# Hybrid block (grouped-norm conv attention, axial attention, routed experts) on one Trainium2 core: a new order of positions in the tiles, x kept from its first load on two queues, and three small edits in attention, axial scores and routing

**Profiler page.** How to read it: one execution, slowest core, us unless ns; L and a number is a source line. 1 busy time by engine, 2 the same in 40 slices (tenths; PEclk the granted TensorE clock), 3 DMA queues, 4 the chain that set the end, 5 groups by cost and what they waited for, 6 DMA issues and landing times.

```text
span 870.7 us, 22770 instructions
## 1 busy us (share of the span) xinstructions
PE 775.1 (89%) x8182; PEld 484.1 (56%) x8182; DVE 617.6 (71%) x1522; ACT 430.0 (49%) x828; POOL 393.9 (45%) x450
## 2 busy tenths in 40 slices
PE   4789999999987899699988788889999999999970
PEld 3757777777765566387776633233444443434450
DVE  6568989898874676438879757777666667676754
ACT  2536666666662344345534254554545454545540
POOL 1044555545541111004777773777744444444550
PEclk9969999999995999899989889899999999999995
DMA  6027301111008960000004112222232323222109
GB/s 217 1 44 115 56 12 24 26 27 27 3 2 267 338 201 3 2 2 15 28 28 73 31 40 37 52 50 52 52 54 39 52 40 50 44 48 36 26 7 289
DMA packets 182358, 54.64 MB, mean 63 GB/s; under 512 B 157472, under 2 KB 176897, under 8 KB 182000
## 3 DMA queue, kind: packets, MB, share of 16 engines
q1 hardware_dynamic: 168688, 43.44, 23.8%
q0 software_dynamic: 8704, 8.54, 3.0%
q10 hardware_dynamic: 4864, 1.31, 0.7%
HBM read 25.19 MB, written 28.51 MB: 62 GB/s over the span
## 4 chain that ended last, share of the span: by engine, by line
PE 42%; DVE 10%; issue 3%; ACT 2%; DMA 1%; ACTq 0%; POOL 0%; SPq 0%; DVEq 0%; POOLq 0%
PE bank L1344 19%; PE bank L1365 10%; PE bank L1282 2%; PE bank L1377 2%; PE bank L1352 2%; PE bank L1369 2%; PE bank L1273 1%; PE bank L1255 1%; PE bank L1264 1%; PE bank L1291 1%; DVE av_og L1514 1%; DVE norm_T L1765 1%; ACT norm_T L1472 1%; DVE residual L1785 1%; DVE norm_T L1783 1%
## 5 line engine op out<-in xcount | busy, mean ns | idle before, releaser
L1765 DVE TENSOR_TENSOR norm_T<-norm_T,bank 128x512 f32<-128x512 f32 (+7 forms) x234 | 136.6, 591 | 100.1 <-ACT norm_T L1472 96.0
L1236 POOL DMA_INDIRECT chosen_out<-ex_out,ex_id x144 | 142.6, 990 | 126.3 <-DVE norm_T L1765 63.9
L1344 PE MATMUL bank<-ex_xt,ex_w 64*128 64x512 f32 (+7 forms) x780 | 183.4, 590 | 17.5 <-DVE norm_T L1765 7.3
L1227 POOL DMA_INDIRECT slot_x<-rows,slots x128 | 124.3, 971 | 86.6 <-issue 70.6
L1472 ACT ACTIVATE norm_T<-bank 128x512 f32<-128x512 f32 (+7 forms) x234 | 122.4, 526 | 82.7 <-PE bank L1344 78.3
L1344 PEld LDWEIGHTS bank<-ex_xt,ex_w 64*128 64x128 f32 x780 | 71.1, 189 | 98.8 <-issue 63.3
L1365 PE MATMUL bank<-norm_T,ex_w 128*64 128x512 f32 (+7 forms) x390 | 102.1, 576 | 0.8 <-ACT ex_w L1459 0.8
L451 POOL TENSOR_TENSOR probs<-shifted,win_rden 128x512 f32<-128x512 f32 x64 | 66.7, 1043 | 14.5 <-DVE win_rden L623 8.5
L1365 PEld LDWEIGHTS bank<-norm_T,ex_w 128*64 128x64 f32 x390 | 29.7, 139 | 69.1 <-issue 64.2
L1465 ACT ACTIVATE norm_T<-bank 128x512 f32<-128x512 f32 (+7 forms) x39 | 21.8, 559 | 80.8 <-PE bank L1369 80.8
L443 POOL TENSOR_TENSOR xp<-norm_T,one_of_each 128x256 fp32r<-128x256 f32 x32 | 19.7, 615 | 83.9 <-PE ps_c L512 83.7
(11 more groups left out here) (266 smaller groups left out, 1471.0 us busy)
## 6 DMA issues: line engine op xcount, KB each, us to landing
slot_x<-blank SPq DMA_DIRECT2D x1, 17028.0 KB, 56.4
ex_x<-slot_x SPq DMA_DIRECT2D x128, 64.0 KB
norm_T<-chosen_out SPq DMA_DIRECT2D x8, 512.0 KB, 7.1
w_rows<-in_L_ffn_w_dram SPq DMA_DIRECT2D x32, 84.0 KB
wlocal_in<-in_L_conv_w_local_dram SPq DMA_DIRECT2D x6, 384.0 KB, 9.9
chosen_out<-ex_out,ex_id POOLq DMA_INDIRECT x144, 2.2
...
```

The lines of the kernel that those rows point to most:

```text
L1227: eng.indirect_dma_start(s.slot_x[:, :], bass.IndirectOffsetOnAxis(slot[:, k, tile:tile + 1], 0), rows[m % RING][:, k, t, :], None).then_i ...
L1236: eng.indirect_dma_start(s.chosen_out[:, :], bass.IndirectOffsetOnAxis(ex_id[k % OUTS][some, j:j + 1].bitcast(U32), 0), out[k % OUTS][some ...
L1344: eng.matmul(ps[b][:, 0:width(k)], w13[par][halves(i), c * HCHUNK:(c + 1) * HCHUNK], xt[par][halves(i), 0:width(k)], start=True, stop=True ...
L1765: eng.tensor_tensor(h[par][:, c, columns(c, k)], act[c % DEEP][:, columns(c, k)], ps_3[c % deep3(k)][:, columns(c, k)], ALU.mult).then_inc ...
```

**Timings so far.**

| what | us |
|---|---|
| three executions | 868.36 median, 866.83 to 872.11 |
| the profiled execution: its time | 872.92 |
| its span from the first to the last instruction | 870.7 |
| busy: PE, DVE, ACT, POOL | 775.1 (89%), 617.6 (71%), 430.0 (49%), 393.9 (45%) |
| conv attention, with its prologue | 0 to 260 |
| axial weights and scores | 260 to 366 |
| dispatch | 366 to 501 |
| experts | 501 to 849 |
| addition and store | 849 to 870.7 |

**Reference program.**

```python
x = x + conv_block(_gn(x))                      # group norm over 32 groups of 2 channels
#   q, k, v: 1x1 convolutions to 8 heads of 32; softmax attention inside 8x8 windows;
#   plus a 3x3 convolution of v with b_local; then a 1x1 convolution to 64 channels with b_out
t = x.reshape(32, 256, 64)
t = t + axial(_ln_t(t))                         # layer norm, gamma, beta; q, k, v, gate (sigmoid)
#   att = softmax over images t of sum over positions l of q[s,l,h] . k[t,l,h]: one 32x32 matrix a head
#   o[s,l,h] = sum_t att[s,t,h] v[t,l,h], gated, times Wo, plus bo
t = t + ffn(_ln_t(t))                           # 8 experts, hidden 682, the 2 best of each token
#   out = sum_e gate[n,e] * w2[e] @ (silu(w1[e] @ x) * (w3[e] @ x))
```

**Patch.** A tile now holds one position of each quarter of 32 images: partition quarter x 32 + image. x is loaded so at once by `load_x`, in eight transfers of 32 partitions, quarters 0 and 1 from SP's queue and 2 and 3 from ACT's; it stays in `residual`, and the second load is gone. The conv weights are issued by GpSimd ahead of its masks; `part_mean` is made by seven selections for the new order of partitions; `turned_bank`, `by_position` and `out_rows` follow the order, so that a partition's eight tiles of a part of the output are 2 KB in a row. In attention the product L482 is gone. In the axial scores z is written twice side by side (128x1024) and turned by four transposes a group; VectorE does both copies of the second group behind the norm, where one stood ahead of it. In routing the tile is turned by four transposes of two tiles each, and the three products of the ranks become two.

```diff
@@ -122,19 +123,23 @@
         def turned_bank(step):
-            return psA[:, step % 2 * 2:step % 2 * 2 + 2, :].rearrange("p k n -> p (k n)").rearrange("p (c b q) -> p b q c", c=WIN, q=QUARTER)
+            return psA[:, step % 2 * 2:step % 2 * 2 + 2, :].rearrange("p k n -> p (k n)").rearrange("p (c q b) -> p b q c", c=WIN, q=QUARTER)
...
+        def load_x(eng, quarters):
+            src = a["x"].rearrange("b (q r) c e -> q b (r c) e", q=QUARTER)
+            for h in range(2):
+                some = slice(h * LHALF, (h + 1) * LHALF)
+                for q in quarters:
+                    eng.dma_start(x[q * BATCH:(q + 1) * BATCH, some, :], src[q][:, some, :]).then_inc(x_in[h], 16)
+
         with nc.Block() as block:
             @block.sync
             def _(eng):
-                src = a["x"].rearrange("b (q r) c e -> (b q) (r c) e", q=QUARTER)
-                for h in range(2):
-                    some = slice(h * LHALF, (h + 1) * LHALF)
-                    eng.dma_start(x[:, some, :], src[:, some, :]).then_inc(x_in[h], 16)
+                load_x(eng, (0, 1))
                 local = a["L0_conv_w_local"].rearrange("u v (k p) n -> k p (u v) n", p=P)
...
@@ -145,24 +150,24 @@
             def _(eng):
+                for dst, src in ((wq, a["L0_conv_w_q"]), (wk, a["L0_conv_w_k"]), (wv, a["L0_conv_w_v"])):
+                    eng.dma_start(dst[:, :], src.rearrange("a b c n -> (a b c) n")).then_inc(loads, 16)
+                eng.dma_start(wout[:, :, :], a["L0_conv_w_out"].rearrange("a b (k p) n -> p (a b k) n", p=P)).then_inc(loads, 16)
                 eng.memset(s.ident[:, :], 0.0).then_inc(filled, 1)
                 eng.wait_ge(filled, 1)
                 eng.affine_select(out=s.ident[:, :], in_=s.ident[:, :], compare_op=ALU.not_equal, fill=1.0,
                                   base=0, pattern=[[-1, P]], channel_multiplier=1).then_inc(ident_n, 1)
-                eng.memset(part_mean[:, :], 1.0 / (4 * QUARTER)).then_inc(filled, 1)
-                eng.wait_ge(filled, 2)
-                eng.affine_select(out=part_mean[:, :], in_=part_mean[:, :], compare_op=ALU.is_ge, fill=0.0,
-                                  base=0, pattern=[[-QUARTER, BATCH], [0, QUARTER]], channel_multiplier=1).then_inc(filled, 1)
-                eng.wait_ge(filled, 3)
-                eng.affine_select(out=part_mean[:, :], in_=part_mean[:, :], compare_op=ALU.is_ge, fill=0.0,
-                                  base=QUARTER - 1, pattern=[[QUARTER, BATCH], [0, QUARTER]], channel_multiplier=-1).then_inc(blocks_n, 1)
+                eng.memset(part_mean[:, :], 0.0).then_inc(filled, 1)
+                for q in range(1 - QUARTER, QUARTER):
+                    eng.wait_ge(filled, 1 + q + QUARTER)
+                    eng.affine_select(out=part_mean[:, :], in_=part_mean[:, :], compare_op=ALU.not_equal, fill=1.0 / (4 * QUARTER),
+                                      base=q * QP, pattern=[[-1, P]], channel_multiplier=1).then_inc(filled, 1)
...
@@ -248,9 +253,7 @@
-                for dst, src in ((wq, a["L0_conv_w_q"]), (wk, a["L0_conv_w_k"]), (wv, a["L0_conv_w_v"])):
-                    eng.dma_start(dst[:, :], src.rearrange("a b c n -> (a b c) n")).then_inc(loads, 16)
-                eng.dma_start(wout[:, :, :], a["L0_conv_w_out"].rearrange("a b (k p) n -> p (a b k) n", p=P)).then_inc(loads, 16)
+                load_x(eng, (2, 3))
                 eng.wait_ge(w_turned, 1)
...
@@ -422,9 +425,6 @@
                 load_rows(1)
-                x = a["x"].rearrange("b (h4 r) c e -> b (h4 r c) e", r=1).rearrange("b (g q) e -> q b g e", q=4)
-                for q in range(4):
-                    eng.dma_start(s.x1[q * BATCH:(q + 1) * BATCH, :, :], x[q]).then_inc(s.x1_in, 16)
                 axial_loads(eng, s, a)
...
@@ -479,7 +479,6 @@
                     wait(eng, sub_n, 2 * n)
-                    eng.matmul(ps_s[0][0:D, 0:2], s.ident[:, 0:D], s.ident[:, 0:2], start=True, stop=True)
                     for t in range(2):
...
@@ -566,11 +565,11 @@
-                by_position = s.conv[:, :].rearrange("p (l b) -> p b l", b=BATCH)
+                by_position = s.conv[:, :].rearrange("p (t q b) -> p b q t", b=BATCH, q=QUARTER)
                 def evict(n):
                     eng.wait_ge(o_n, n + 1)
-                    eng.activation(by_position[:, n, :], onto_bank(n), ACT.Identity, bias=s.conv_bias[:, 0:1]).then_inc(evict_n, 1)
+                    eng.activation(by_position[:, n], onto_bank(n).rearrange("p (q t) -> p q t", q=QUARTER), ACT.Identity, bias=s.conv_bias[:, 0:1]).then_inc(evict_n, 1)
...
@@ -837,9 +836,7 @@
                     for t in range(GROUP):
-                        for i in range(2):
-                            last = eng.matmul(ps_x[halves(i), t * P:(t + 1) * P], z[j // 2 % 2][:, j % 2 * GROUP + t, :], s.ident[:, :],
-                                              start=True, stop=True)
+                        last = eng.transpose(ps_x[:, t * P:(t + 1) * P], z[j // 2 % 2][:, j % 2 * GROUP + t].rearrange("p i c -> p (i c)"), s.ident[:, :])
                     last.then_inc(x_n, 1)
...
@@ -934,15 +929,16 @@
                         eng.tensor_scalar(b.var[:, :], b.var[:, :], (1 + eps) / C, eps * eps, ALU.mult, ALU.add).then_inc(var_n, 1)
-                    if m >= 1:
-                        right_side(2 * m - 1, 1)
                     if m < PAIRS:
                         newton_norm(eng, mine, b, root_n, m + 1)
                         eng.wait_ge(center_n, m + 1)
                         wait(eng, x_n, 2 * (m - 1))
-                        eng.tensor_tensor(z[m % 2][:, :, :], b.xc[:, :, :], b.rstd[:, :].unsqueeze(2).to_broadcast(wide), ALU.mult).then_inc(z_n, 1)
+                        twofold = [P, PAIR, 2, C]
+                        eng.tensor_tensor(z[m % 2][:, :, :, :], b.xc[:, :, :].unsqueeze(2).to_broadcast(twofold),
+                                          b.rstd[:, :].unsqueeze(2).unsqueeze(3).to_broadcast(twofold), ALU.mult).then_inc(z_n, 1)
                         eng.wait_ge(z_n, m + 1)
                     if m >= 1:
+                        right_side(2 * m - 1, 1)
                         right_side(2 * m - 1, 3)
...
@@ -1136,7 +1132,7 @@
         half_n, sum_n, stored = sem("fin_first_added"), sem("fin_both_added"), sem("fin_stored")
-        out_rows = out_dram.rearrange("b r c e -> b (r c) e").rearrange("b (g j) e -> j b g e", j=4)
+        out_rows = out_dram.rearrange("b r c e -> b (r c) e").rearrange("b (j g) e -> j b g e", j=4)
...
@@ -1286,10 +1282,9 @@
                     eng.wait_ge(gc_n, min(2 * (2 * m + 2) + 2, 2 * GROUPS))
-                    for t in range(PAIR):
-                        pair, i = divmod(t, 2)
-                        last = eng.matmul(home_of_x(m)[halves(i), pair * P:(pair + 1) * P], xc[m % 2][:, t, :], s.ident[:, :],
-                                          start=True, stop=True)
+                    for pair in range(GROUP):
+                        last = eng.transpose(home_of_x(m)[:, pair * P:(pair + 1) * P], xc[m % 2][:, 2 * pair:2 * pair + 2, :].rearrange("p t c -> p (t c)"),
+                                             s.ident[:, :])
                     last.then_inc(x_n, 1)
...
@@ -1297,10 +1292,10 @@
                     by_token = "p e t -> p t e"
-                    places = ps_q[:, RANKS].rearrange("p (t e) -> p t e", e=EXPERTS)
-                    eng.matmul(places, lower[:, :], chosen[:, :, 1:PAIR + 1].rearrange(by_token), start=True, stop=False)
-                    eng.matmul(places, ones[:, :], ahead[:, :, 0:PAIR].rearrange(by_token), start=False, stop=True)
-                    eng.matmul(ps_q[:, COUNTS], ones[:, :], ahead[:, :, PAIR], start=True, stop=True).then_inc(ranked_n, 1)
+                    places = ps_q[:, RANKS.start:COUNTS.stop].rearrange("p (t e) -> p t e", e=EXPERTS)
+                    eng.matmul(places, ones[:, :], ahead[:, :, :].rearrange(by_token), start=True, stop=True)
+                    eng.matmul(places[:, 0:PAIR, :], lower[:, :], chosen[:, :, 1:PAIR + 1].rearrange(by_token), start=False, stop=True,
+                               skip_group_check=True).then_inc(ranked_n, 1)
```

16 lines of the change are left out of this document (7 added, 9 removed).

**Forecast.** TensorE was taken to set the pace in attention and axial scores, handing work in turn with VectorE in dispatch. Terms -0.3 + 4.8 + 6.1 + 4.5 + 1.9 = 17.0 us gave 855.9 profiled, median 851.4; range 845 to 861.

**Outcome.** New time over old: 0.9876, so faster.

| | before | after |
|---|---|---|
| median of five runs, us | 868.36 (866.81 to 872.11) | 859.55 (858.32 to 860.76) |
| profiled execution, us (span) | 872.92 (870.7) | 858.32 (856.6) |
| mean granted clock in it | 0.940 | 0.951 |

The ratio is 0.9876 (95% interval 0.9842 to 0.991): 8.8 us less. Forecast were 17.0 less. In the pair of profiled executions the difference is 14.6 us, and there every term can be read. First the page and the stretches of after, to be held beside the earlier trace rows: the granted clock in 40 slices, then busy time by stretch with clock, DMA share and GB/s at the end of the row.

A forecast was written before the change was run, and what follows sets the result against it.

The forecast's parts named there:

- the offset: Last step: profiled execution before lay 4.6 us above its median, so 855.9 forecast for after became a median of 851.4.
- Start, -0.3: Loading of x and weights at program start: later weights partly covered, 0.3 us lost, between 0.5 gained and 2 lost.
- I take no change for them: At the start: VectorE's statistics begin at 6.43 us and last to 14.61, unchanged by x's new transfers.
- Attention, 4.8: Attention loop: removing the small product gives TensorE 0.15 us back 32 times, 4.8 us; bounds 0 and 6.
- rival B: Attention: the small product stood in a gap that is there anyway, so nothing is gained; 856 us, chance 0.18.
- Axial scores, 6.1: Axial scores: four transposes for eight products, ScalarE limiting every second group; 6.1 us gained, bounds 3 and 9.4.
- Dispatch, 4.5: Token dispatch: 0.13 us per usual chunk, 0.6 in the first, 3.4 for three at low clock; 4.5, bounds 1 and 7.
- End, 1.9: Final stores: longer 2 KB runs let the last issue start 1.9 us earlier; bounds 0 and 2.5.
- A: Axial scores and dispatch: ScalarE and the copies give way, so the transposes gain in full; 846 us, chance 0.12.
- C: Axial scores: TensorE has less to do between waits and the clock falls to 0.86; 861 us, chance 0.09.
- D: Attention stretch: the clock falls to a mean of 0.86, 32 us more; 883 us, chance 0.03.
- E: Start: weights land 8 us later and shift everything by that; 859 us, chance 0.03.

The follow-up runs named there:

- a_again: The changed kernel run again with no edit, on another chip: 859.59 us, ratio 0.987 to the kernel before.
- b_small_gone: The kernel before with only the small product ahead of the attention scores removed: 863.10 us, ratio 0.9924.
- fe_vorder_back: Changed kernel with the slots' blank fill issued early and VectorE's first copy of the odd group again ahead of the Newton steps: 862.41 us, ratio 0.9885.

**Why the prediction was right, and where not.**

The sign and the range held (845 to 861, measured 859.55); the point forecast of 851.4 was 8.2 us too low, and the gain came out at half of the forecast, 1.5 us inside the range's upper end. That the range held is in part luck, since the two largest faults, in the offset and at the start, lie outside what its bounds were made for. Of the 8.2, 2.4 lie in the sum (855.9 forecast for a profiled execution, 858.32 measured) and 5.8 in the last step.

**"It lies 4.6 above the median, so the median comes to 851.4."** The largest miss. The 4.6 us were taken over unchanged, but they belonged to one execution of the kernel before, and the changed kernel's profiled execution lay 1.2 us below its own median. The gain read from the two traces, 14.6, therefore holds 5.8 us that this pair of medians does not, and 3.2 that the medians on the chip of a_again (11.4 apart) do not. A part of it is seen: in the trace of before the clock was low for 17 us in the first images, in its second trace for 13.7, in that of after for only 6.8, and the first two rounds differ by 3.0 us. The rest is open.

**Start, -0.3.** Failed at "I take no change for them": x came at 273 GB/s and not 353, and 2.5 us were lost (2.2 in a_again). The bound of 2 was too near. The prediction took from the Trainium skill, "SBUF — State Buffer", Door 1, that with a group of 32 partitions in either half all ports are in use, and so expected the old rate; on the chip two such groups were slower than 128 partitions.

**Attention, 4.8.** The round is 6.23 to the hundredth, and rival B is ruled out. The stage gained 7.6 us in the pair of traces, but 2.7 of them are the clock in the first two rounds (3.0 less the 0.3 of two small products). It varies between executions of one kernel, so that part is luck and not shown to be the edit's. By medians the product is worth 7.5 and 7.75 us, within intervals that hold 4.8. The trace had shown a low clock there, and the prediction spoke only of losses from the clock.

**Axial scores, 6.1.** The trace gave 3.6. The pair came to 9.35 instead of 9.25: the half that ScalarE was to hold gained 0.06 and not 0.14, as the scores wait 0.32 us for VectorE's copy of y, which the right side starts and no transpose can hasten. ScalarE's turn-over ends 0.2 us before the right side starts (where TensorE does wait for it, at the stage's first right side, the start follows in 0.05), and the right side starts 1.08 us behind the scores, as where nothing holds it. Named was the wrong engine, with nearly the right size. What was missing is the idle time "issue" beside the blank fill, 3.5 instead of 2.2 us: it stood in the trace of before and was left out as a constant. With the fill away, the new form of the stage takes 83.7 us; the old one took 91.9 in the first trace of before, of which 3.1 lie in spacings of right sides over the regular 5.95 and 4.03, so 88.8 without the stops: the edit itself is worth 5.1 of the 6.1, and 1.5 of that was lost to longer stops. The claim that the order of VectorE's work had to change with it was right: 0.64 a pair (0.53 said).

**Dispatch, 4.5.** Right for the usual chunks (0.13 forecast, about 0.1) and nearly for the first (0.6 forecast, 0.45). The 3.4 us for three chunks at the low clock are not shown: 2.9 appeared, but with a clock phase that changes such a stretch by 5 us whatever the edit; at the same clock 1 to 2 us of them are the edit's, by the estimate above. The prediction's own parts, 1.97 - 0.86 and 0.2 to 0.4 a chunk, give 3.9 to 4.5 for three, not 3.4.

**End, 1.9.** 2.0 measured, by the mechanism given; a kernel with the old stores, b_small_gone, again ends 5.4 us behind its last addition.

**The rivals.** A did not come, because of the copies. C and D did not come with the change. In the one trace of fe_vorder_back, where TensorE waits 5.9 us for z instead of 3.2, a dip stands at the end of the axial scores that no other trace has; that the waiting brought it is not shown. E was right that something is late at the start, but by luck: with x where it said weights, at a third of its price.
